# Spacing the embedding gathers: a memset behind each in the ramp, PE step ends as marks after it

### What is the reference?

```python
e = stack([tbl_f[ids[:, f]] for f in range(40)], axis=1)   # 2048 x 40 x 64
viW = einsum('bpd,pde->bpe', e[:, i_idx, :], W)            # 780 pairs i < j
z = einsum('bpe,bpe->bp', viW, e[:, j_idx, :])             # 2048 x 780
h = concatenate([z, dense_ctx], axis=1)
h = maximum(h @ W_top1 + b_top1, 0)                        # 796 -> 512
h = maximum(h @ W_top2 + b_top2, 0)                        # 512 -> 256
y = h @ W_top3
```

### What was edited?

In the first group, from the fifth pair on, GpSimd runs a memset of 32 partitions by 512 columns behind each gather and waits for its end; elsewhere it does so once behind the last gather of a pair. Gathers of the later groups wait for marks computed from the order of TensorE steps: counts of finished units, quads or network steps at which, by the step times in `STEP_US`, at least 1.7 us have gone by since the mark before. Positions move as well: first-group transposes from the tenth pair on stand at the smaller of 4.5 units ahead of need and 10.2 r - 48 (before: 6.4 m - 16), and in later groups pair m's gathers start at unit 130 + 10 (m - 20) (before: 112) and its transposes 14.8 units after that (before: 18.3).

```diff
--- before.py
+++ after.py
@@ -72,8 +72,8 @@
 
 U_SLOTS, P_SLOTS, STAGE_SLOTS = 3, 12, 6
 BATCH = 2
-PACE = 6.4
-RAMP_UNITS, UNITS_PER_PAIR, PAIR_LEAD = 112, 10, 18
+RAMP_UNITS, UNITS_PER_PAIR, PAIR_LEAD = 130, 10, 14.5
+RUN_PAIRS = 4
 MLP_STEPS = N1 // P128 + N2 // P128 + 1
 TOTAL = GROUPS * NU
 
@@ -84,16 +84,8 @@
     g, r = divmod(m, PAIRS)
     if g == 0:
         first = START[PAIRS - 1 - r]
-        return first - 0.5 + 0.01 * r if r < 9 else min(first - 4.5, PACE * m - 16)
+        return first - 0.5 + 0.01 * r if r < 9 else min(first - 4.5, 10.2 * r - 48)
     return RAMP_UNITS + UNITS_PER_PAIR * (m - PAIRS) + PAIR_LEAD + 0.3
-
-
-def gather_after(m, i):
-
-
-    if m < PAIRS:
-        return 0
-    return RAMP_UNITS + UNITS_PER_PAIR * (m - PAIRS) + i * UNITS_PER_PAIR // (2 * TILES)
 
 
 def red_at(q):
@@ -123,6 +115,32 @@
 U_AT = {s: k for k, s in enumerate(U_USES)}
 
 
+STEP_US = {"main": 0.855, "red": 0.86, "tr": 0.68, "mlp": 4.7}
+GATHER_GAP = 1.7
+
+
+def gather_marks():
+
+
+
+    ends, at, count = [], 0.0, {"main": 0, "red": 0, "tr": 0, "mlp": 0}
+    for kind, *_ in PE_STEPS:
+        at += STEP_US[kind]
+        count[kind] += 1
+        ends.append((at, kind, count[kind]))
+    unit_end = {c: t for t, kind, c in ends if kind == "main"}
+    marks, k = [], 0
+    for m in range(PAIRS, GROUPS * PAIRS):
+        due = unit_end[int(RAMP_UNITS + UNITS_PER_PAIR * (m - PAIRS))]
+        for _ in range(2 * TILES):
+            while ends[k][0] < due or ends[k][1] == "tr":
+                k += 1
+            marks.append(ends[k][1:])
+            due = ends[k][0] + GATHER_GAP
+    return marks
+
+
+GATHER_MARKS = gather_marks()
 ZP = 1 + ZT // 2
 
 
@@ -168,6 +186,7 @@
         Zps = ctx.enter_context(nc.psum_tensor("Zps", [P128, 2, GB], fp32))
 
         idx_loaded = sem("idx_loaded")
+        rested = sem("rested")
         consts_loaded = sem("consts_loaded")
         ident_zeroed = sem("ident_zeroed")
         ident_ready = sem("ident_ready")
@@ -185,6 +204,8 @@
         z_done = sem("z_done")
         mlp_out = sem("mlp_out")
         y_written = sem("y_written")
+
+        rest = ys[32:64, :]
 
         block = ctx.enter_context(nc.Block())
 
@@ -218,17 +239,25 @@
             pool.affine_select(out=ident[:, :], in_=ident[:, :], compare_op=ALU.not_equal, fill=1.0, base=0,
                                pattern=[[-1, P128]], channel_multiplier=1).then_inc(ident_ready, 1)
             pool.wait_ge(idx_loaded, 16)
+            pool.wait_ge(ident_ready, 1)
+            rests = 0
             for m in range(GROUPS * PAIRS):
                 g, r = divmod(m, PAIRS)
                 wait(pool, tr_done, m - STAGE_SLOTS + 1)
                 for t in range(TILES):
                     for f in range(2):
-                        wait(pool, mul_done, gather_after(m, 2 * t + f))
+                        if m >= PAIRS:
+                            kind, count = GATHER_MARKS[2 * TILES * (m - PAIRS) + 2 * t + f]
+                            pool.wait_ge({"main": main_done, "red": red_done, "mlp": mlp_done}[kind], count)
                         field = 2 * (PAIRS - 1 - r) + f
                         pool.indirect_dma_start(
                             out=stage[:, m % STAGE_SLOTS, t, D * f:D * f + D], out_offset=None, in_=tables[field][:, :],
                             in_offset=bass.IndirectOffsetOnAxis(ap=idx[:, g * TILES + t, field:field + 1], axis=0),
                         ).then_inc(gathered[m % STAGE_SLOTS], 16)
+                        if RUN_PAIRS <= m < PAIRS or (t, f) == (TILES - 1, 1):
+                            rests += 1
+                            pool.memset(rest, 0.0).then_inc(rested, 1)
+                            pool.wait_ge(rested, rests)
 
         @block.scalar
         def _(act):
```

### Where does the old version spend its time?

One profiled execution on the slowest core, in us unless ns is written; L12 is line 12 of the kernel. 1 busy time (PEld: TensorE's weight loads), 2 busy tenths in 40 slices (PEclk: granted clock), 3 DMA queues, 4 the chain that ended last, 5 costly groups with the idle time before them and its releaser, 6 DMA issues.

```text
span 1288.3 us, 42902 instructions
## 1 busy us (share of the span) xinstructions
PE 1240.4 (96%) x19696; PEld 445.1 (35%) x19696; DVE 949.3 (74%) x805; ACT 81.5 (6%) x125; POOL 604.4 (47%) x646
## 2 busy tenths in 40 slices
PE   1689999999999999999999999999999999999999
PEld 0133333333333333333333333333333333333333
DVE  0367888888637888888834888888863688889980
ACT  0000000000010000000011000000001000000001
POOL 6777774555414555555522555555542355510000
PEclk9999999999999999999999999999999999999999
DMA  4223222223112222222311222222221222212100
GB/s 167 48 53 86 69 69 62 80 62 84 36 29 58 66 78 64 79 66 63 83 30 33 63 68 77 62 82 64 62 58 31 55 63 75 71 50 64 43 3 0
DMA packets 33562, 79.02 MB, mean 61 GB/s; under 512 B 12068, under 2 KB 12580, under 8 KB 33256
## 3 DMA queue, kind: packets, MB, share of 16 engines
q1 hardware_dynamic: 12768, 55.13, 13.0%
q0 software_dynamic: 20480, 21.01, 8.9%
q10 hardware_dynamic: 136, 0.14, 0.0%
HBM read 76.22 MB, written 0.01 MB: 59 GB/s over the span
## 4 chain that ended last, share of the span: by engine, by line
PE 93%; POOL 5%; issue 2%; DMA 0%; DVE 0%; ACT 0%; DVEq 0%
PE Ups L335 53%; PE Zps L353 25%; PE Ups L363 8%; POOL stage L228 5%; PE Ups L320 3%; PE Ups L370 2%; PE Zps L348 1%; PE Ups L376 1%; DMA stage<-tbl,idx 0%; DMA idx<-ids 0%; DVE P L292 0%; ACT V L241 0%; ACT ys L268 0%; DVEq L193 0%
## 5 line engine op out<-in xcount | busy, mean ns | idle before, releaser
L292 DVE TENSOR_TENSOR P<-Ups,V 128x1024 f32<-128x1024 f32 x800 | 948.9, 1221 | 301.7 <-PE Ups L335 300.9
L228 POOL DMA_INDIRECT stage<-tbl,idx x640 | 603.7, 943 | 530.8 <-DVE P L292 423.7
L335 PE MATMUL Ups<-V,wf 64*32 64x512 f32 x12800 | 791.6, 595 | 6.1 <-ACT V L241 6.1
L353 PE MATMUL Zps<-P,half 64*32 64x512 f32 x6144 | 408.9, 589 | 0.0
L335 PEld LDWEIGHTS Ups<-V,wf 64*32 64x32 f32 x12800 | 235.6, 107 | 426.7 <-issue 422.2
L353 PEld LDWEIGHTS Zps<-P,half 64*32 64x32 f32 x6144 | 118.1, 107 | 210.1 <-issue 144.3
L241 ACT COPY V<-Ups 128x512 f32<-128x512 f32 x80 | 46.9, 586 | 853.4 <-PE Ups L320 853.4
L363 PE MATMUL Ups<-z,w1s 128*128 128x512 f32 x224 | 99.6, 598 | 0.0
L320 PE MATMUL Ups<-ident,stage 128*128 128x128 f32 x320 | 54.1, 293 | 39.5 <-DMA stage<-tbl,idx 36.4
L320 PEld LDWEIGHTS Ups<-ident,stage 128*128 128x128 f32 x320 | 34.7, 144 | 107.1 <-DVE P L292 61.5
L363 PEld LDWEIGHTS Ups<-z,w1s 128*128 128x128 f32 x224 | 41.5, 190 | 58.3 <-issue 55.7
(11 more groups left out here) (12 smaller groups left out, 2.6 us busy)
## 6 DMA issues: line engine op xcount, KB each, us to landing
wf<-w_units SPq DMA_DIRECT2D x80, 640.0 KB, 4.1
stage<-tbl,idx POOLq DMA_INDIRECT x640, 2.5
w1s<-w SPq DMA_DIRECT2D x1, 1792.0 KB, 11.7
w2s<-w SPq DMA_DIRECT2D x1, 512.0 KB, 12.1
idx<-ids SPq DMA_DIRECT2D x1, 320.0 KB, 3.0
z<-dense_t ACTq DMA_DIRECT2D x4, 32.0 KB, 1.9
y<-ys ACTq DMA_DIRECT2D x4, 2.0 KB
w3s<-w SPq DMA_DIRECT2D x1, 1.0 KB, 11.8
```

The source lines that it names most:

```text
L228: pool.indirect_dma_start(out=stage[:, m % STAGE_SLOTS, t, D * f:D * f + D], out_offset=None, in_=tables[field][:, :], in_offset=bass.Indi ...
L292: dve.tensor_tensor(P[:, n % P_SLOTS, :, :], Ups[:, slot, :, :], v, ALU.mult).then_inc(mul_done, 1)
L335: last = pe.matmul(Ups[out, slot, b, :], wf[rows, c % W_SLOTS, at:at + 32], V[rows, g % 2, pair, :], start=True, stop=True)
L353: last = pe.matmul(Zps[out, h, :], half[rows, 31 - at:63 - at], P[rows, n % P_SLOTS, strip % 2, :], start=start, stop=stop)
```

### How long did it take before?

| what | before |
|---|---|
| median of 3 runs | 1291.03 us (1290.78 to 1292.64) |
| the profiled execution's own time | 1290.42 us |
| span of its profile | 1288.3 us |
| TensorE busy | 1240.4 us (96%) |
| VectorE busy | 949.3 us (74%) |
| GpSimd busy | 604.4 us (47%) |
| chain that ended last | PE 93%, POOL 5%, issue 2% |
| TensorE waits for gathers | 36.4 us in 6 waits, the longest 17.1 us |
| a gather | 943 ns on GpSimd, 2.5 us from issue to landing |

### Faster or slower?

Slower: a run takes 2.4% more time than it did.

The changed kernel takes 1322.81 us (1321.22 to 1323.06, 8 runs) where the kernel before, timed beside it, takes 1291.05 us: 31.8 us more by these medians. The ratio of the means is 1.0239, interval 1.0228 to 1.025. The span of the profiled execution grew by 32.1 us, from 1288.3 to 1320.4.

The account below looks back on a forecast made before the run. TensorE was taken to bound the kernel, waiting for gathers in the ramp and full afterwards. Its lost time would grow from 49 to 74 us, 25 us more, with nothing given back: 1316 us, range 1300 to 1332.

Parts of the forecast that it names:

- TensorE waits for gathers in the ramp, and a pair will take 14 us in place of 10: First group: memsets and waits stretch gather starts from 1.25 to 1.75 us, so a pair takes 14 us, not 10.
- Pair 11 binds, and the loss grows by 25 us: First group: TensorE's largest lost time moves from pair 7, 49 us, to pair 11, 74 us, 25 us more.
- The second group's first transposes may add a few microseconds: Start of group two: transposes stand ahead of the first group's last pair while GpSimd is late; a few microseconds, unpriced.
- Nothing later gives it back, and the later marks change nothing: After the ramp: TensorE is full to the end, so the loss stays and waiting for later marks can at best change nothing.
- the prediction's other side: Ramp: pauses vanish in GpSimd overlap or gathers shorten, later transposes leave room for units; about 1287 us, chance of faster 0.08.

### Why was the prediction right?

**The main cause.** Lost time means here the time at which a TensorE step starts, less the TensorE work that stands ahead of it in the fixed order; the ramp is the first group. The memsets behind the gathers, with the waits for their end, delay the field pairs for which TensorE is waiting during the first group. With every memset taken out and all else of the change kept, the kernel took 1290.12 us against 1290.65 before; with them 1322.81. Of the 32 us, 25.4 are lost in the ramp and 6.8 where the second group's first pair comes late, each to about 0.4.

**"TensorE waits for gathers in the ramp, and a pair will take 14 us in place of 10": right.** The prediction took 1.75 us from gather to gather, inside its 1.72 to 2.0. The trace has 1.76: 0.95 for the gather, 0.54 for the memset (estimated 0.48), and one gap of 0.27 us, since a memset starts without a gap behind a gather.

**"Pair 11 binds, and the loss grows by 25 us": right in the difference, 5 us low at both ends.** The prediction (which counts pairs from 0) took for the loss the largest lost time of any pair: 49 us at pair 7 before, 74 at pair 11 after. The last wait for a gather of the first group does fall on pair 11 after the change, at 160.02 us, but the losses were measured as 54.4 and 79.8. What was left out is that first-group transposes from the tenth pair on stand up to 4.5 units ahead of the units that need them, so a late pair holds up units that don't depend on it. After the change 56 units stand ahead of pair 11's transposes, not 60, which is 5.1 us. Before it pair 9, with 36 units ahead and not 40, binds in place of pair 7: it starts at 105.44 us, with 52.3 us lost. The profile puts its wait of 1.61 us down to a VectorE product, but the pair's last gather, issued at 102.83 us and with 2.5 to its landing, came in at about the same time; in the kernel without memsets the same wait, 1.58 us, is put down to the gather. A later step of the kernel before waited another 1.47 us for a VectorE product. Counting the units in the fixed order would have shown the first part at both ends. That the two errors, 5.4 and 5.8 us, fell out of the difference was partly luck: the four units left out weigh 5.1 us after, but before only 3.3 beyond pair 7's 49, and the 1.47 us for VectorE is most of the rest there.

**"The second group's first transposes may add a few microseconds": right, and it should have had a price.** It is the term that brings 25 to 32, and the prediction added nothing for it. In the fixed order these transposes, at unit 144.8, stand ahead of the first group's last pair at 145.8, while GpSimd, slowed by about 0.5 us with each gather, only begins their gathers at 273 us. TensorE waited 3.75 us, ran its next unit in 1.96 us in place of 1.06, and waited 1.16 us for ScalarE; this last wait comes from the place of the transposes, since the kernel with every memset taken out has it too. With these transposes moved 3.5 units back and nothing else changed, the kernel took 1317.06 us, 5.8 less.

**"Nothing later gives it back, and the later marks change nothing": right.** Later transpose steps stand 13.62 us apart before and after. The kernel before never waited for a gather of groups two to four, and the kernel after only for the first pair of group two, so spacing them one by one had nothing to win.

**Where the pauses stand decides what they cost.** With memsets behind every gather only from pair 12 on, which keeps half of that run, the loss was 5.8 us and not half of 32. That rules out one price for every pause, by contention or otherwise. VectorE's products took 1221 ns on average with all the memsets and 1220 without.

**The moved positions are a shield, not a gain.** With the memsets put alone into the kernel before, where the first group's last pair stands at unit 105.6, the kernel took 1358.85 us (one execution). The whole change, with the new positions, takes 36 us less. The marks, which that kernel lacks too, have no part in it: it waited for no gather behind the first group. Without memsets the positions are worth nothing measurable, where the prediction's other side, in which the pauses cost nothing, had put them at about 4 us (1287): with all memsets taken out they saved some 2 us in the ramp and lost most of it again where the second group's first transposes now stand.

**The lower clock is mostly a consequence.** Two lines of the kernel after, a wait and the two units behind it, then two units of the kernel before:

```profile
36.51 1.09 PE L349 MATMUL Ups<-ident,stage 128*128 128x128 f32 x4 [5.04 <-DMA stage<-tbl,idx]
...
38.36 3.67 PE L364 MATMUL Ups<-V,wf 64*32 64x512 f32 x32 [0.77 <-ACT V L270]
```

```profile
37.34 3.67 PE L335 MATMUL Ups<-V,wf 64*32 64x512 f32 x32 [0.77 <-ACT V L241]
```

The granted clock after the change is 0.51 from 38.3 to 42.0 us, and two units there take 3.67 us at the lower of TensorE's two levels, 1.2 GHz, against 1.95 at 2.4. Up to 104 us TensorE sat idle for about 5 us ahead of most pairs. The Trainium skill, "TensorE: Matmul & The Clock Gate", section on the HAM clock gate, says that the clock has these two states and that idleness throttles it; the two durations agree, at a ratio of 1.88. The kernel before has such stretches too: two units took 3.3 us or more in four places before the change and in seven after it. Its profile shows a granted clock of 1.00 from 37.3 to 41.0 us all the same, where two units took 3.67 us, so the durations are the surer sign. Most of the slow running costs nothing, since the engine then waits for the next gather anyway: behind the 3.67 us at 105.39 us in the kernel after, it still waited 2.14 us for its next pair. Only where it carries past the last wait for a gather does it count. In the kernel with the second group's transposes moved back, pair 9's ran at the low clock (1.08 us for a step of 0.63), no gather was waited for after it, and pair 11's transposes stood 1.1 us later than in the changed kernel. With memsets behind every gather only from pair 12 on, 1.7 us were lost in this way behind the last wait.

### What carries over to other kernels?

Keep an account of lost time: at a few marks in a fixed instruction order, subtract the work ahead of the mark from its time. It tells at once in which stretch two kernels part, and here it gave the difference of the spans to a tenth of a microsecond. Pacing a producer pays nothing where its consumer is already full, and costs its whole length where the consumer waits for it; if pauses are wanted at all, put them behind the point where the last such wait falls. When a producer gets slower, check every fixed position behind it, in the next stage too: a step that stands just ahead of the data costs its wait, and a restart at the low clock besides.

### What did the runs show of the hardware that was not expected?

A memset on GpSimd begins directly behind an indirect gather (at 45.40 us behind one that ran from 44.47 for 0.94), while a gather behind a gather leaves 0.30 us and one behind a memset 0.27. So a 0.54 us memset stretched the period by 0.51 us (1.25 to 1.76), a little less than its own length: there is still one gap in a period, and it is 0.27 in place of 0.30.

A gather took 2.5 us from issue to landing in the kernel before. The Trainium skill, "DMA: Bandwidth & Descriptors", section "Anatomy of one DMA — SWDGE (gpsimd) path", gives about 2.0 us plus the bytes over 436 GB/s; for the 32 KB of a gather (128 rows of 64 fp32 values) an estimate from that is 2.1 us, somewhat under the trace.
